# Convolution of k and v on half blocks

### What does this kernel compute?

```python
x = x + _L0_conv_ref(_gn(x), ...)      # x: (8, 256, 64, 64) float32
x = x + _L1_conv_ref(_gn(x), ...)      # 3x3 convolution of rounded values

def _L0_conv_ref(x, w_qkv, w_dw, w_pw, w_proj):   # 32 heads of 8 channels
    qkv = _conv2d(x, w_qkv)                                  # 1x1
    agg = _conv2d(qkv, w_dw, groups=3 * td, pad=2)           # 5x5, each channel alone
    agg = _conv2d(agg, w_pw, groups=3 * HEADS)               # 8 to 8 channels of a head
    ms = jnp.concatenate([qkv, agg], axis=1)
    q, k, v = ...                                            # split; relu on q and k
    kv = jnp.einsum('bgnd,bgne->bgde', k, v)                 # v with a column of ones
    out = jnp.einsum('bgnd,bgde->bgne', q, kv)
    out = out[..., :-1] / (out[..., -1:] + EPS)
    return _conv2d(out, w_proj)
```

### Which lines change?

The 8x8 input patch is cut into four half blocks, each two rows of positions high. A partition set of 128 now holds one half block (two rows of positions by four columns by 8 channels, 64 rows) at the horizontal shift 0 in the lower 64 partitions and at shift 1 in the upper 64. The two middle half blocks meet all 128 output columns; the outer two reach only two of the four output rows, and multiply 64 columns. For k and v the raw grids are loaded into both halves of the partitions, in four transfers a head and kind, into one buffer in place of two; kernels of k and v are half as large. Order of preparation on ScalarE becomes v, k, q, VectorE's work on the next k moves one pair earlier, and loads are issued among the stores. The convolution of q is as before.

```diff
@@ -882,6 +882,9 @@
     KIND = {"k": 0, "v": 1, "q": 2}
     BLOCKS = S // BLK
     SHIFTS = ((0, 0), (0, 1), (1, 0), (1, 1))
+
+
+    HALVES = ((1, 0, 2, 0, 128), (0, 1, 0, 0, 128), (0, 0, 4, 0, 64), (1, 1, 0, 64, 64))
     with ExitStack() as st:
         def sb(name, shape, dt):
             return st.enter_context(nc.sbuf_tensor("c_" + name, shape, dt))
@@ -892,8 +895,8 @@
             signals.append(Signal(st.enter_context(nc.semaphore("c_" + name)), per, unit))
             return signals[-1]
 
-        P = [{k: sb(f"P{k}{i}", [128, NB, GRID], f32) for k in KIND} for i in range(2)]
-        W5 = [{k: sb(f"W5{k}{i}", [128, 2 * TW], f16) for k in KIND} for i in range(2)]
+        P = {k: sb(f"P{k}", [128, 2, NB * GRID], f32) for k in KIND}
+        W5 = [{k: sb(f"W5{k}{i}", [128, 2 * TW if k == "q" else TW], f16) for k in KIND} for i in range(2)]
         Q16 = [sb(f"Q16{i}", [128, NB, 2, NBLK], f16) for i in range(2)]
         KT = [sb(f"KT{i}", [128, 2, 4, 128], f16) for i in range(2)]
         VT = [sb(f"VT{i}", [128, 2, 4, 130], f16) for i in range(2)]
@@ -901,7 +904,8 @@
         SHIFTED = GW * BLOCKS
         X = [{k: sb(f"X{k}{i}", [128, NB, 2, 2, SHIFTED], f16) for k in KIND} for i in range(2)]
 
-        p_in = [{k: signal(f"p_in_{k}{i}", 1, 16) for k in KIND} for i in range(2)]
+        p_in = {k: signal(f"p_in_{k}", 4, 16) for k in "kv"}
+        q_in = [signal(f"q_in{i}", 1, 16) for i in range(2)]
         w_in = [{k: signal(f"w_in_{k}{i}", BLK, 16) for k in KIND} for i in range(2)]
         q_stored = [signal(f"q_stored{i}", NB, 16) for i in range(2)]
         zeroed = signal("zeroed", 2)
@@ -923,13 +927,21 @@
 
         def rows_of_blocks(kind, odd, i, part):
 
-            half, dx = i // 2, i % 2
-            return view(X[odd][kind], ((half * 4 * 2 + part) * 2 + dx) * SHIFTED,
+            half, which = i // 2, i % 2
+            return view(X[odd][kind], ((half * 4 * 2 + part) * 2 + which) * SHIFTED,
                         (4 * SHIFTED, 4), (BLOCKS, GW), (1, BLOCKS))
 
         def grid_rows(kind, odd, i):
-            half, dx = i // 2, i % 2
-            return view(P[odd][kind], half * 4 * GRID + dx, (GRID, 4), (GW, GW), (1, BLOCKS))
+
+            half, which = i // 2, i % 2
+            at = odd * NB * GRID + which if kind == "q" else which * NB * GRID
+            return view(P[kind], at + half * 4 * GRID, (GRID, 4), (GW, GW), (1, BLOCKS))
+
+        def wait_grids(e, kind, odd, use, h):
+            if kind == "q":
+                e.wait_ge(q_in[odd].sem, q_in[odd].at(use, 0))
+            else:
+                e.wait_ge(p_in[kind].sem, p_in[kind].at(h, 3))
 
         with nc.Block() as block:
             @block.sync
@@ -937,22 +949,37 @@
                 def load_kernels(odd, h, kind, again=True):
                     if again:
                         sp.wait_ge(full[kind].sem, full[kind].at(h - 2, PAIRS - 1))
+                    at = (KIND[kind] * HEADS + h) * (32 * 2 * EROW)
                     for a in range(BLK):
-                        sp.dma_start(W5[odd][kind][a * 32:(a + 1) * 32, :],
-                                     dview(K.kern5, (KIND[kind] * HEADS + h) * (32 * 2 * EROW) + (BLK - 1 - a) * 4 * D,
-                                           (2 * EROW, 32), (EHALF, 4), (1, TW // 2))).then_inc(w_in[odd][kind].sem, 16)
-
-                def load_grids(odd, h, kind, again=True):
+                        if kind == "q":
+                            src = dview(K.kern5, at + (BLK - 1 - a) * 4 * D, (2 * EROW, 32), (EHALF, 4), (1, TW // 2))
+                        else:
+                            src = dview(K.kern5, at + (1 - a // 2) * EHALF + (BLK - 1 - a % 2) * 4 * D,
+                                        (2 * EROW, 32), (EROW, 2), (1, TW // 2))
+                        sp.dma_start(W5[odd][kind][a * 32:(a + 1) * 32, :], src).then_inc(w_in[odd][kind].sem, 16)
+
+                def load_q(odd, h, again=True):
                     if again:
-                        sp.wait_ge(split[kind].sem, split[kind].at(h - 2, 3))
-                    sp.dma_start(P[odd][kind][:], dview(K.grids, (KIND[kind] * HEADS + h) * (D * POS * NB * GRID),
-                                                        (NB * GRID, POS), (POS * NB * GRID, D), (1, NB * GRID)))\
-                        .then_inc(p_in[odd][kind].sem, 16)
-
-                def store(odd, h):
-                    for b in range(NB):
-                        if b % 2 == 0:
-                            sp.wait_ge(done["q"].sem, done["q"].at(h, b // 2))
+                        sp.wait_ge(split["q"].sem, split["q"].at(h - 2, 3))
+                    sp.dma_start(P["q"][:, odd, :], dview(K.grids, (KIND["q"] * HEADS + h) * (D * POS * NB * GRID),
+                                                          (NB * GRID, POS), (POS * NB * GRID, D), (1, NB * GRID)))\
+                        .then_inc(q_in[odd].sem, 16)
+
+                def load_halves(kind, h, again=True):
+                    if again:
+                        sp.wait_ge(split[kind].sem, split[kind].at(h - 1, 3))
+                    for low in range(2):
+                        for dx in range(2):
+                            n = NB * GRID - dx
+                            sp.dma_start(P[kind][dx * 64:(dx + 1) * 64, low, 0:n],
+                                         dview(K.grids, (KIND[kind] * HEADS + h) * (D * POS * NB * GRID)
+                                               + low * (POS // 2 * NB * GRID) + dx,
+                                               (NB * GRID, POS // 2), (POS * NB * GRID, D), (1, n)))\
+                                .then_inc(p_in[kind].sem, 16)
+
+                def store(odd, h, m):
+                    sp.wait_ge(done["q"].sem, done["q"].at(h, m))
+                    for b in (2 * m, 2 * m + 1):
                         sp.dma_start(dview(K.qconv, h * (D * POS * 2 * NBLK) + b * (2 * 128 * POS * 2 * NBLK),
                                            (2 * NBLK, POS), (POS * 2 * NBLK, D), (1, 2 * NBLK)),
                                      view(Q16[odd], b * 2 * NBLK, (1, 2 * NBLK))).then_inc(q_stored[odd].sem, 16)
@@ -962,15 +989,25 @@
                         for kind in KIND:
                             load_kernels(1 - odd, h + 1, kind)
                     if further:
-                        for kind in KIND:
-                            load_grids(odd, h + 2, kind)
-                    store(odd, h)
+                        load_q(odd, h + 2)
+                    store(odd, h, 0)
+                    if further:
+                        load_halves("v", h + 2)
+                    store(odd, h, 1)
+                    store(odd, h, 2)
+                    if further:
+                        load_halves("k", h + 2)
+                    store(odd, h, 3)
 
                 for kind in KIND:
-                    load_grids(0, 0, kind, again=False)
+                    if kind == "q":
+                        load_q(0, 0, again=False)
+                    else:
+                        load_halves(kind, 0, again=False)
                     load_kernels(0, 0, kind, again=False)
-                for kind in KIND:
-                    load_grids(1, 1, kind, again=False)
+                load_q(1, 1, again=False)
+                load_halves("k", 1)
+                load_halves("v", 1)
                 with sp.Fori(0, HEADS // 2 - 1) as hp:
                     for odd in range(2):
                         body(sp, odd, 2 * hp + odd)
@@ -1004,8 +1041,8 @@
 
             @block.scalar
             def _(act):
-                def rows_high(kind, odd, use, former):
-                    act.wait_ge(p_in[odd][kind].sem, p_in[odd][kind].at(use, 0))
+                def rows_high(kind, odd, use, h, former):
+                    wait_grids(act, kind, odd, use, h)
                     act.wait_ge(full[kind].sem, full[kind].at(former, PAIRS - 1))
                     for i in range(4):
                         act.activation(rows_of_blocks(kind, odd, i, 0), grid_rows(kind, odd, i), ACT.Copy)\
@@ -1034,10 +1071,10 @@
                         split_v(m)
                         split_q(m)
                         if following and m < 3:
-                            rows_high("vqk"[m], 1 - odd, hp + odd, h - 1)
+                            rows_high("vkq"[m], 1 - odd, hp + odd, h + 1, h - 1)
 
                 for kind in "kvq":
-                    rows_high(kind, 0, 0, -1)
+                    rows_high(kind, 0, 0, 0, -1)
                 act.wait_ge(zeroed.sem, zeroed.at(0, 1))
                 heads(act, body)
 
@@ -1087,9 +1124,9 @@
                         low_v(m)
                         low_q(m)
                         head_sums(m)
-                        if following and m >= 2:
-                            rows_low(1 - odd, h + 1, 2 * m - 4)
-                            rows_low(1 - odd, h + 1, 2 * m - 3)
+                        if following and m in (1, 2):
+                            rows_low(1 - odd, h + 1, 2 * m - 2)
```

(17 more changed lines are left out.)

### Where does the old version spend its time?

One profiled execution on the slowest core, in us unless ns is written; L12 is line 12 of the kernel. 1 busy time (PEld: TensorE's weight loads), 2 busy tenths in 40 slices (PEclk: granted clock), 3 DMA queues, 4 the chain that ended last, 5 costly groups with the idle time before them and its releaser, 6 DMA issues. The chain is left out here.

```text
span 3286.9 us, 73345 instructions
## 1 busy us (share of the span) xinstructions
PE 3042.2 (93%) x28192; PEld 2069.6 (63%) x28192; DVE 1949.9 (59%) x3459; ACT 1397.3 (43%) x2097; POOL 1241.7 (38%) x848
## 2 busy tenths in 40 slices
PE   3999999999999997999999999999977999999999
PEld 1556565665656665878888888788853555545554
DVE  7666665666665553454444444444547788777873
ACT  2636455463636344554554555455512222222220
POOL 4133130414223125544554454455445444444430
PEclk9999999999999998999999999999978999999999
DMA  6585656656484548666665666666433334434331
GB/s 201 167 253 149 197 175 193 186 161 212 138 246 116 192 154 190 156 153 144 158 162 139 141 162 158 142 155 160 101 105 117 111 118 137 132 132 135 110 116 71
DMA packets 310011, 504.93 MB, mean 154 GB/s; under 512 B 20528, under 2 KB 203952, under 8 KB 297392
## 3 DMA queue, kind: packets, MB, share of 16 engines
q1 hardware_dynamic: 309680, 500.09, 54.4%
HBM read 277.06 MB, written 222.95 MB: 152 GB/s over the span
## 5 line engine op out<-in xcount | busy, mean ns | idle before, releaser
L1695 PE MATMUL bank<-o_XQ,o_w 128*128 128x512 f16 x2304 | 517.7, 383 | 4.4 <-POOL o_XQ L1345 4.0
L993 POOL TENSOR_TENSOR c_Xv<-c_Pv,c_Xv 128x1088 f16<-128x1088 f32 x128 | 275.6, 2187 | 576.6 <-ACT c_Xv L1011 576.6
L116 PE MATMUL bank<-c_W5k,c_Xk 128*128 128x128 f16 x2048 | 355.0, 221 | 54.5 <-issue 33.0
L1695 PEld LDWEIGHTS bank<-o_XQ,o_w 128*128 128x128 f16 x2304 | 225.2, 98 | 274.2 <-issue 10.3
L117 PE MATMUL bank<-c_W5k,c_Xk 128*128 128x128 f16 x2048 | 354.8, 221 | 0.0
L118 PE MATMUL bank<-c_W5k,c_Xk 128*128 128x128 f16 x2048 | 354.8, 221 | 0.0
L116 PE MATMUL bank<-c_W5v,c_Xv 128*128 128x128 f16 x2048 | 350.9, 219 | 3.6 <-issue 3.6
L117 PE MATMUL bank<-c_W5v,c_Xv 128*128 128x128 f16 x2048 | 350.9, 219 | 0.0
L118 PE MATMUL bank<-c_W5v,c_Xv 128*128 128x128 f16 x2048 | 350.8, 219 | 0.0
L116 PE MATMUL bank<-d_XH,d_wqh 128*128 128x512 f16 x768 | 294.2, 383 | 30.0 <-DVE d_XL L523 12.3
L117 PE MATMUL bank<-d_XH,d_wql 128*128 128x512 f16 x768 | 294.1, 383 | 0.0
(11 more groups left out here) (179 smaller groups left out, 8147.5 us busy)
## 6 DMA issues: line engine op xcount, KB each, us to landing
grids<-d_G SPq DMA_DIRECT2D x48, 2312.0 KB, 12.0
c_Pk<-grids SPq DMA_DIRECT2D x32, 1156.0 KB, 8.3
c_Pv<-grids SPq DMA_DIRECT2D x32, 1156.0 KB, 13.7
c_Pq<-grids SPq DMA_DIRECT2D x32, 1156.0 KB, 17.6
d_X<-xp SPq DMA_DIRECT2D x32, 1024.0 KB, 13.3
d_XR<-xp SPq DMA_DIRECT2D x64, 512.0 KB, 4.2
x1a<-d_XR SPq DMA_DIRECT2D x64, 512.0 KB, 5.9
qconv<-c_Q SPq DMA_DIRECT2D x256, 128.0 KB, 6.4
```

What stands on the lines that cost most here:

```text
L116: nc.tensor.matmul(out, wh, mh, start=start, stop=False)
L993: pool.tensor_tensor(rows_of_blocks(kind, odd, i, 1), grid_rows(kind, odd, i), rows_of_blocks(kind, odd, i, 0), ALU.subtract).then_inc(spl ...
L1695: ins = nc.tensor.matmul(ps(("c", i))[:], w1[:, tap * 2 + kt, mt * 128:(mt + 1) * 128], view(XQ[par], kt * PADW * PADW + (8 * n + tap // 3 ...
```

### How fast was the old version?

| | us |
|---|---|
| median of three runs (lowest, highest) | 3295.0 (3286.52, 3296.12) |
| the profiled execution, its time | 3288.72 |
| the profiled execution, its span | 3286.9 |
| PE busy over the span | 3042.2 (93%) |
| DVE, ACT, POOL busy over the span | 1949.9, 1397.3, 1241.7 |
| of 200 us of the second stage (1500 to 1700): PE busy | 192.12 |
| same stretch: DVE, ACT, POOL busy | 97.36, 103.29, 92.85 |
| same stretch: idle of PE before the first matmul of a k convolution, three times | 7.9 |

### What was expected?

PE (31.2 us a head) and the nearly full transfer queue (31.5) were taken as about equal bounds; with some idle time 32.5 us a head, 3.9 saved, 125 us in all, gave 3170 us. Predicted 3165 us, range 3128 to 3215.

### Faster or slower?

Run time went up by 4.4%.

The changed kernel takes 3437.2 us (median of four runs, 3434.2 to 3447.6) beside 3295.6 us for the kernel before. The ratio is 1.0442, 95% interval 1.0412 to 1.0472: slower, where 3165 us was forecast.

The account below looks back on a forecast made before the run.

Parts of the forecast that it names:

- That the narrow matmuls cost half: Second stage, PE: 64-column matmuls about 0.029 us against 0.056; 192 a head save 0.027 us each, 5.2 us a head, 166 us.
- That a head needs 31.5 us of the transfer queue, so about 32.5 us in all: Second stage, transfer queue: 23.1 us a head plus 9.6 added, about 1.2 taken away; head taken as 32.5 us, 3.9 saved.
- That full engines hardly touch PE: Second stage: instruction fetch, seen as about 2.6 us PE idle every second head, shares the engines; no separate sum given.
- That copies and subtractions have idle time to spare: Second stage, preparation of grids: copies and subtractions keep their sizes and have idle time to spare; no cost added.
- That PE would go on being nearly the bound: Second stage: PE needs about 31.2 us a head, the transfers 31.5, as long as PE's.
- The rival in the forecast: Second stage: 64-partition transfers at half rate, k and v 38 us of queue, head about 45, kernel near 3570; slower given 0.05.
- the 3129 us that PE alone was given: Whole kernel if PE alone set the second stage: about 31.2 us a head, 3129 us.

### Why was the prediction wrong?

**The main cause.** The changed kernel is slower (3437 against 3296 us) because it moves the raw grids of k and v twice, 236 MB in place of 170 in its second stage, and the transfer engines cannot carry that in the time of a head without keeping others waiting. With only half of each row loaded, all else as changed, the kernel took 3293 us, a ratio to before of 1.0037 in place of 1.0442: 133 us back. The second cause is the new order of preparation, which lets VectorE and GpSimd slow each other: with the former order put back alone the ratio was 1.0187 (84 us back), and together with half rows 0.9843, 3232.6 us (197 us back).

**That the narrow matmuls cost half: right.** Matmuls of 64 columns follow each other after 0.03 us, as forecast from matmuls of 16 columns. The saving on PE was put at 166 us; PE's busy time in the stage fell by 106 us (1115.9 to 1009.9), since the granted clock fell from 0.99 to 0.90 with the waits. With half rows and the former order, at a clock of 0.95, PE was busy 134 us less than before. So the step seems right at an even clock, which no run had.

**That a head needs 31.5 us of the transfer queue, so about 32.5 us in all: the step that failed.** A head took 40.4 us. The estimate priced each added 1156 KB at 4.8 us of a queue with sixteen engines, and let a head be hardly longer than its transfers. But a transfer of 64 rows whose source has 8 positions outermost had eight packets in flight and not sixteen: exactly eight for 42% of the time, and fewer than eight for 3%. The mean share over sixteen engines stayed at 66.5%, and while eight were in flight 157 GB/s moved, against 232 with 14 or more. k's four transfers were in 30 us after their issue, ScalarE waited 193 us for raw grids, and PE 176 us for the splits of the results of k and v into high and low halves, which stand behind those copies. With the grid rows ordered so that the same 64-row transfers go to sixteen engines, ScalarE's wait fell to 19 us and the stage from 1292 to 1229 us. The queue was then busy 78.3% of 38.4 us a head, 30.1 us, near the 31.5 of the forecast. So the sum of the transfers was sound for sixteen engines; that they would use sixteen was wrong, and that a head could be nearly as short as its transfers did not come true either. The rule by which the transfer is spread stands in the Trainium skill ("DMA: Bandwidth & Descriptors", "Why a DMA increments its semaphore by 16 and not by 1"); the trace agrees with it.

**That full engines hardly touch PE: under-priced.** The forecast named the fetch of instructions beside the transfers but gave it no sum. PE's idle time at a turn of the loop (every two heads), 2.3 to 2.9 us before, was 2.2 to 7.6 us in the changed kernel and 6.7 to 8.4 us when the grids used all sixteen engines. With sixteen engines and the former order of preparation together, late grids gone and 10 us of waits for split k, PE still had 187 us of idle time for which the profile shows no releaser, and the kernel took 3383 us. The Trainium skill ("Runtime: NRT & Kernel Launch", "Instruction fetch mechanics") says that instructions come by DMA in blocks of 16 KiB; packets of 16384 bytes in the trace's instruction queue agree. PE's sequencer spends these waits in the branch at the end of the loop, and at all 14 turns such a packet ended 1.3 to 1.7 us before the branch did. In the kernel before it began 0.9 to 1.6 us after the branch, with the engines nearly free of loads; in the run on sixteen engines it began 4.1 to 5.7 us after it, with all of them full. That these stalls are the fetch is read from this, and not isolated by a run of its own; for the shorter ones inside a head it is not shown.

**That copies and subtractions have idle time to spare: wrong.** In the new order VectorE's subtraction for k runs while GpSimd works on q: 58 of 128 were slow, all of them beside one of GpSimd's, and none before. Its mean rose from 1.28 to 1.98 us (up to 3.28), GpSimd's from 2.19 to 2.69. These pairs stand in front of the split of k on VectorE, for which PE still waited 2.2 us in nearly every head when only half rows were loaded. From there, going back to the former order took PE's waits for split k from 64 to 4.5 us (20 us of waits for the next k's low halves came up) and the kernel from a ratio of 1.0037 to 0.9843. The Trainium skill ("SBUF — State Buffer", "Who interferes with whom") says that a VectorE instruction with two SBUF inputs contends with a GpSimd one that reads SBUF, over shared ports that are an exclusive lock. The trace agrees in size: the longest VectorE one is 2.0 us over its own 1.28, less than one of GpSimd's 2.19.

**The start of the stage, not in the sum.** The first k matmul is 16 us later (1265.3 for 1249.0), and the first wait for v is 23.5 us instead of 3.6: together 36 us that the loads cost where nothing hides them. With the same bytes on sixteen engines PE's two waits were 21.8 and 9.6 us in place of 34.2 and 23.5 (18.4 and 3.6 before the change), so some 26 of the 36 us went away with sixteen engines.

**That PE would go on being nearly the bound: wrong.** With the two outer products at 128 columns again PE was busy 152 us longer, and the stage only 46 us.

**The rival in the forecast** (transfers to 64 partitions at half the rate, 3570 us) named half of it: half the engines are used, but each moves a row in 0.43 instead of 0.67 us in the mean, so the rate falls by a quarter to a third and not by half, and the loss was 142 us, not 275.

**What stays open.** How the 133 us divide between the number of engines and the bytes can't be read from one run: the run on sixteen engines traded late grids for stalls of PE. The change also left k and v one raw buffer each in place of two and moved their loads between the stores; no run put that back, so its part in the late grids is not measured. With both causes eased (half rows, former order) the kernel was still 103 us above the 3129 us that PE alone was given; the late start, a clock of 0.95 and 84 us of "issue" stand in its profile.

### What carries over to other kernels?

Before adding transfers, see on how many engines a transfer lands: compare its outermost dimensions with those of the old one, and read a queue share of two thirds with suspicion when small transfers take 8 us to land. Here a stage whose engines were 63% busy on average had no room for 39% more bytes (236 for 170 MB), since late data, PE's stalls at loop turns and the clock that drops with the waits all charged for it. When preparation moves in the order, check which engine works beside it, and not only whether the engine itself has idle time.

### What did the runs show of the hardware?

- Rows of 9244 bytes with mostly eight packets in flight took 0.43 us each in the mean, rows of 9248 bytes with sixteen 0.67 us: 172 and 222 GB/s. All packets counted, 157 GB/s moved with exactly eight in flight and 232 with 14 or more. Half of the engines gave two thirds to three quarters of the rate.
- PE stood still for 6.7 to 8.4 us at a loop turn when sixteen engines were full (98 to 100% from the branch to the instruction packet), and 2.3 to 2.9 us when they were nearly idle there (0 to 5%). The instruction packet began 4.1 to 5.7 us after the branch in the one case and 0.9 to 1.6 us after it in the other.
- One VectorE subtraction of two SBUF operands took 1.28 us alone and up to 3.28 us beside GpSimd's, and GpSimd's 2.19 us alone and up to 3.26.
